# Layer-1 pass: four query rows for each rank in the table, a gathered pair used as it comes

### What does this kernel compute?

```
q = (x @ Wq + bq).reshape(n, H, C)           # H = 8 heads of C = 32
k = (x @ Wk + bk).reshape(n, H, C)
v = (x @ Wv + bv).reshape(n, H, C)
e = (edge_attr @ We).reshape(-1, H, C)
k_j = k[src] + e
v_j = v[src] + e
alpha = jnp.sum(q[dst] * k_j, axis=-1) / jnp.sqrt(jnp.float32(C))
... softmax of alpha over the edges of each dst ...
out = jax.ops.segment_sum(v_j * alpha[:, :, None], dst, num_segments=n)
```

### Which lines change?

The table `q` has four rows for each rank instead of two. A pair that begins at an odd place holds the same query twice, a pair that begins at an even place holds the query of one rank and that of the next. The index of a pair is twice the rank less `same` of its second edge, so the pair comes from DRAM as it is needed. The predicated copies of `edge_pass` and their mask go. In `layer1_tables` each column needs three scatters instead of two (one of a double row, two of single rows), ScalarE writes the scaled query twice in place of VectorE's scaling of a whole group, and GpSimd starts on a column as soon as that column is copied.

```diff
 # edge_pass
-                        ap=c.q_of[:, t:t + 1], axis=0)).then_inc(gq[u], 16)
+                        ap=c.q_of[:, t // 2:t // 2 + 1], axis=0)).then_inc(gq[u], 16)
...
                     copy(at[:, :, 0], mt[:, :, B])
-                    for m in range(B // 2):
-                        nc.vector.copy_predicated(q[:, u, m, D:2 * D], alike[:, u, 2 * m + 1:2 * m + 2].to_broadcast([P, D]),
-                                                  q[:, u, m, 0:D])
                     v.drain()
...
-                nc.scalar.activation(kept[:, u, :], c.same[:, at_], ACT.Copy)
-                nc.scalar.activation(alike[:, u, :], c.same[:, at_], ACT.Copy).then_inc(marked, 1)
+                nc.scalar.activation(kept[:, u, :], c.same[:, at_], ACT.Copy).then_inc(marked, 1)
 # layer1_tables, GpSimd
             for g in range(NG):
-                pool.wait_ge(rows, g + 1)
-                c.alone(pool)
                 for j in range(GT):
-                    for n in range(2):
-                        pool.indirect_dma_start(c.q, bass.IndirectOffsetOnAxis(ap=slots[:, n, g * GT + j:g * GT + j + 1], axis=0),
-                                                qrow[:, g % 2, j, :], None).then_inc(sc[g % 2], 16)
+                    pool.wait_ge(q_copied, g * GT + j + 1)
+                    c.alone(pool)
+                    i = g * GT + j
+                    pool.indirect_dma_start(pairs, at_slot(0, i), twice[:, g % 2, j, :, :].rearrange("p r d -> p (r d)"),
+                                            None).then_inc(sc[g % 2], 16)
+                    for n in range(1, 3):
+                        pool.indirect_dma_start(c.q, at_slot(n, i), twice[:, g % 2, j, 0, :], None).then_inc(sc[g % 2], 16)
 # layer1_tables, VectorE
-            ts(slots[:, 0, :], rank[:], 2.0, 2.0, ALU.mult, ALU.add)
-            ts(slots[:, 1, :], rank[:], 2.0, 1.0, ALU.mult, ALU.add).then_inc(slots_made, 1)
+            ts(slots[:, 0, :], rank[:], 2.0, 1.0, ALU.mult, ALU.add)
+            ts(slots[:, 1, :], rank[:], 4.0, 4.0, ALU.mult, ALU.add)
+            ts(slots[:, 2, :], rank[:], 4.0, 1.0, ALU.mult, ALU.add).then_inc(slots_made, 1)
...
-                nc.vector.tensor_scalar(qrow[:, par], qrow[:, par], float(C) ** -0.5, None, ALU.mult).then_inc(rows, 1)
+                v.sem_inc(rows, 1)
 # layer1_tables, ScalarE, for each column j of a group
+                    if ahead:
+                        turned_rows(g + 1, 1 - par, j)
+                    act.wait_ge(q_biased, g * GT + j + 1)
+                    last = nc.scalar.activation(twice[:, par, j, :, :], qrow[:, par, j, :].unsqueeze(1).to_broadcast([P, 2, D]),
+                                                ACT.Copy, scale=float(C) ** -0.5)
+                    last.then_inc(q_copied, 1)
 # reload_edges
-            nc.vector.tensor_scalar(c.q_of[:], count[:], offs[:, 0:1], None, ALU.add)
+            nc.vector.tensor_scalar(count[:], count[:], offs[:, 0:1], 2.0, ALU.add, ALU.mult)
+            v.drain()
+            nc.vector.tensor_tensor(c.q_of[:], count[:, 0:T:2], c.same[:, 1:T:2], ALU.subtract)
 # build
-    c.kv, c.q = dram("kv", (NI * P, 512)), dram("q", (2 * NI * P + 2, D))
+    c.kv, c.q = dram("kv", (NI * P, 512)), dram("q", (4 * NI * P + 2, D))
```

More of the change, by code:

```diff
@@ L1024, in edge_pass @@
         pb = lambda n: s.enter_context(nc.psum_tensor(f"e1_{n}", [P, 512], FP32))
-        alike = sb("alike", [P, U, B], I32)
         kv, q, ea = sb("kv", [P, U, B, 512]), sb("q", [P, U, B // 2, 2 * D]), sb("ea", [P, U, B, D])
@@ L2002, in layer1_tables @@
         xln, xT = sb("xln", [P, GT, D]), sb("xT", [P, 2, 2, GT * P])
-        start, slots = sb("start", [P, NI], I32), sb("slots", [P, 2, NI], I32)
+        start, slots = sb("start", [P, NI], I32), sb("slots", [P, 3, NI], I32)
         some, rank, zeros, ids = (sb(n, [P, NI]) for n in ("some", "rank", "zeros", "ids"))
@@ L2007, in layer1_tables @@
         qrow, kvrow, srow = sb("qrow", [P, 2, GT, D]), sb("kvrow", [P, 2, GT, 2 * D]), sb("srow", [P, GT, D])
+        twice = sb("twice", [P, 2, GT, 2, D])
         psT = [pb("psT0"), pb("psT1")]
@@ L2011, in layer1_tables @@
             "ld", "vin", "root", "xr", "tr", "tc", "mm", "od", "rows", "st0", "st1"))
-        starts_in, counted, summed, slots_made, numbered, q_free, sc0, sc1, ends_in, turned = (sem(n) for n in (
-            "starts_in", "counted", "summed", "slots_made", "numbered", "q_free", "sc0", "sc1", "ends_in", "turned"))
+        starts_in, counted, summed, slots_made, numbered, twice_free, sc0, sc1, ends_in, turned = (sem(n) for n in (
+            "starts_in", "counted", "summed", "slots_made", "numbered", "twice_free", "sc0", "sc1", "ends_in", "turned"))
+        q_biased, q_copied, q_free = sem("q_biased"), sem("q_copied"), sem("q_free")
         sc = [sc0, sc1]
@@ L2024, in _ @@
             sp.dma_start(c.q[0:1, :], c.zrow[0:1, 0:D]).then_inc(ends_in, 16)
-            sp.dma_start(c.q[2 * NI * P + 1:2 * NI * P + 2, :], c.zrow[0:1, 0:D]).then_inc(ends_in, 16)
+            sp.dma_start(c.q[4 * NI * P + 1:4 * NI * P + 2, :], c.zrow[0:1, 0:D]).then_inc(ends_in, 16)
             sp.sem_inc(st0, 16)
@@ L2042, in _ @@
                            allow_small_or_imprecise_dtypes=True).then_inc(numbered, 1)
-            pool.sem_inc(q_free, 2)
+            pairs = c.q.rearrange("(r two) d -> r (two d)", two=2)
+            at_slot = lambda n, i: bass.IndirectOffsetOnAxis(ap=slots[:, n, i:i + 1], axis=0)
+            pool.sem_inc(twice_free, 2)
             pool.wait_ge(slots_made, 1)
             for g in range(NG):
-                pool.wait_ge(rows, g + 1)
-                c.alone(pool)
                 for j in range(GT):
-                    for n in range(2):
-                        pool.indirect_dma_start(c.q, bass.IndirectOffsetOnAxis(ap=slots[:, n, g * GT + j:g * GT + j + 1], axis=0),
-                                                qrow[:, g % 2, j, :], None).then_inc(sc[g % 2], 16)
+                    pool.wait_ge(q_copied, g * GT + j + 1)
[5 more added lines that the diff above has]
+                        pool.indirect_dma_start(c.q, at_slot(n, i), twice[:, g % 2, j, 0, :], None).then_inc(sc[g % 2], 16)
                 if g:
-                    pool.wait_ge(sc[1 - g % 2], 2 * GT * 16 * ((g - 1) // 2 + 1))
-                    pool.sem_inc(q_free, 1)
-            pool.wait_ge(sc[(NG - 1) % 2], 2 * GT * 16 * ((NG - 1) // 2 + 1))
+                    pool.wait_ge(sc[1 - g % 2], 3 * GT * 16 * ((g - 1) // 2 + 1))
+                    pool.sem_inc(twice_free, 1)
+            pool.wait_ge(sc[(NG - 1) % 2], 3 * GT * 16 * ((NG - 1) // 2 + 1))
         @block.vector
@@ L2103, in step @@
                     o = psO[j % 2]
-                    tt(qrow[:, par, j, :], o[0][:, 0:D], ball[:, 0:D], ALU.add)
+                    tt(qrow[:, par, j, :], o[0][:, 0:D], ball[:, 0:D], ALU.add).then_inc(q_biased, 1)
                     tt(kvrow[:, par, j, 0:D], o[0][:, D:2 * D], ball[:, D:2 * D], ALU.add)
@@ L2117, in _, with root_of, turned_rows, prepare @@
         def _(act):
-            def root_of(g, par):
+            def root_of(g):
                 act.wait_ge(vin, g + 1)
                 nc.scalar.activation(w["rstd"][:], w["rstd"][:], ACT.Sqrt).then_inc(root, 1)
-                for j in range(GT):
[L2122 to L2126, removed]
+            def turned_rows(g, par, j):
+                act.wait_ge(tr, g * GT + j + 1)
+                nc.scalar.activation(xT[:, par, :, j * P:(j + 1) * P],
+                                     psT[j % 2][:, 0:2 * P].rearrange("p (k n) -> p k n", k=2), ACT.Copy).then_inc(tc, 1)
+            def prepare(g, par):
+                root_of(g)
+                for j in range(GT):
+                    turned_rows(g, par, j)
+            def step(g, par, ahead):
+                if ahead:
+                    root_of(g + 1)
+                act.wait_ge(twice_free, g + 1)
+                for j in range(GT):
+                    if ahead:
+                        turned_rows(g + 1, 1 - par, j)
[3 more added lines that the diff above has]
+                    last.then_inc(q_copied, 1)
+                act.wait_ge(q_copied, (g + 1) * GT)
+                act.sem_inc(q_free, 1)
+            act.sem_inc(q_free, 2)
+            over_groups(act, prepare, step)
         @block.tensor
@@ L2705, in build @@
         c.rec, c.sep, c.same = se("rec1", [P, T, 4], I32), se("sep1", [P, T]), se("same1", [P, T])
-        c.q_of = se("q_of", [P, T], I32)
+        c.q_of = se("q_of", [P, T // 2], I32)
         reload_edges(c)
```

### What does the profiler show before the change?

How to read it: one execution, slowest core, us unless ns; L and a number is a source line. 1 busy time by engine, 2 the same in 40 slices (tenths; PEclk the granted TensorE clock), 3 DMA queues, 4 the chain that set the end, 5 groups by cost and what they waited for, 6 DMA issues and landing times. The chain is left out here.

```text
span 6046.0 us, 50172 instructions
## 1 busy us (share of the span) xinstructions
PE 2936.4 (49%) x13052; PEld 2260.7 (37%) x13052; DVE 3951.0 (65%) x6514; ACT 1425.0 (24%) x2575; POOL 3382.1 (56%) x3333
## 2 busy tenths in 40 slices
PE   7423100000000000157888485887777777775777
PEld 5312100000000000145555332666666666664456
DVE  7367777884455454465333353999999999996763
ACT  1123323331333333111222100222222222221220
POOL 0367767777777777543302234777777777773200
PEclk9655555555555555567999797888888888886888
DMA  3033353332353333332322223999999999994114
GB/s 95 34 98 109 117 160 105 104 105 77 116 208 106 113 106 109 94 123 81 98 63 80 69 98 129 293 299 300 299 298 300 298 301 298 301 298 147 58 45 145
DMA packets 286005, 948.92 MB, mean 157 GB/s; under 512 B 78224, under 2 KB 118807, under 8 KB 244308
## 3 DMA queue, kind: packets, MB, share of 16 engines
q0 software_dynamic: 167376, 470.76, 26.7%
q1 hardware_dynamic: 118484, 476.59, 23.8%
HBM read 626.03 MB, written 332.84 MB: 159 GB/s over the span
## 5 line engine op out<-in xcount | busy, mean ns | idle before, releaser
L1240 PE MATMUL e_psE<-e_we,e_eaT 128*128 128x256 f32 x3136 | 936.0, 427 | 359.1 <-ACT e_eaT L1182 182.4
L1098 POOL DMA_INDIRECT e_kv<-kv,rec x784 | 903.7, 1153 | 359.9 <-issue 209.4
L765 POOL DMA_INDIRECT g_g<-t,rec x784 | 782.4, 998 | 277.4 <-issue 277.4
L765 POOL DMA_INDIRECT g_g<-t,dst_of x784 | 745.2, 951 | 259.6 <-issue 258.1
L1240 PEld LDWEIGHTS e_psE<-e_we,e_eaT 128*128 128x128 f32 x3136 | 668.4, 216 | 486.6 <-ACT e_eaT L1182 193.9
L1398 PE MATMUL j_psM<-ident,tail 128*128 128x128 f32 x32 | 7.1, 413 | 1152.0 <-PEq L53 1152.0
L1241 PE MATMUL e_psE<-e_kv,ident 128*128 128x256 f32 x1568 | 514.6, 413 | 0.0
L802 DVE TENSOR_TENSOR_SCAN g_wv<-g_fx,g_wv 128x2176 f32<-128x2176 f32 x98 | 459.0, 4683 | 0.4 <-issue 0.4
L1105 POOL DMA_INDIRECT e_q<-q,q_of x392 | 382.1, 975 | 119.5 <-issue 119.5
L1398 PEld LDWEIGHTS j_psM<-ident,tail 128*128 128x128 f32 x32 | 6.7, 319 | 1152.7 <-issue 1152.7
L942 ACT ACTIVATE g_st<-g_wv 128x2048 f32<-128x2048 f32 x98 | 376.0, 3836 | 0.0
(11 more groups left out here) (512 smaller groups left out, 6633.6 us busy)
## 6 DMA issues: line engine op xcount, KB each, us to landing
state<-e_st SPq DMA_DIRECT2D x98, 1088.0 KB, 6.1
e_ea<-in_edge_attr SPq DMA_DIRECT2D x98, 896.0 KB, 9.4
state_f<-g_st SPq DMA_DIRECT2D x49, 1088.0 KB, 4.3
state_b<-g_st SPq DMA_DIRECT2D x49, 1088.0 KB, 4.2
m_work<-xs SPq DMA_DIRECT2D x119, 128.0 KB, 2.2
ys<-m_work SPq DMA_DIRECT2D x119, 128.0 KB, 1.7
xs<-g_ta SPq DMA_DIRECT2D x28, 512.0 KB
g_g<-t,rec POOLq DMA_INDIRECT x784
```

What stands on the lines that cost most here:

```text
L765: pool.indirect_dma_start(g[:, u, j, :], None, tab, bass.IndirectOffsetOnAxis(ap=at_, axis=0)).then_inc(gat[u], 16)
L1098: pool.indirect_dma_start(kv[:, u, b, :], None, c.kv, bass.IndirectOffsetOnAxis(ap=c.rec[:, t, 1:2], axis=0)).then_inc(gkv[u][b // 4], 16)
L1240: nc.tensor.matmul(half, eaT[:, m, j, k, :], we[:, k, :], start=(k == 0), stop=False)
```

### How long did it take before?

| What | Before |
|---|---|
| Time, median of 3 runs | 6043.19 us (6043.12 to 6046.69) |
| Span of the profiled execution | 6046.0 us |
| DVE busy | 3951.0 us (65%) |
| POOL busy | 3382.1 us (56%) |
| PE busy | 2936.4 us (49%) |
| ACT busy | 1425.0 us (24%) |
| Scatters of `q`, first and last start | 3508.8 to 3722.1 us |
| Gathers of `kv` in the edge pass, first and last start | 3750.9 to 5482.0 us |
| Data moved | 948.92 MB, 157 GB/s over the span |

### Did it help?

The edit saved 2.5% of the run time.

| What | Before | After |
|---|---|---|
| Time, median | 6043.40 us (6043.12 to 6046.69) | 5889.83 us (5886.42 to 5891.41) |
| Ratio, with its 95% interval | | 0.9745 (0.9731 to 0.9758) |
| Span of the profiled execution | 6046.0 us | 5887.5 us |
| First attribute copy `e_at` of the edge pass to its last, 97 steps | 3779.0 to 5500.0 us, 17.74 us a block | 3751.0 to 5344.5 us, 16.43 us a block |
| GpSimd's first to last `kv` gather | 1731.1 us | 1602.8 us |

Both medians are of four runs. The change makes the kernel 2.5% faster, by 154 us. Between the two profiled executions (158.5 us apart), 128.3 us come from the edge pass (the last line of the table) and 20.7 us from the table stage with `reload_edges`: from the load of the zero row of `q` to the first `kv` gather it took 3459.6 to 3750.9 us before and 3454.4 to 3725.0 us after.

The account below looks back on a forecast made before the run. It took VectorE to pace the edge pass, GpSimd as next limit and the DMA engines as a partial brake. From 6043 us it took 105 us for the edge pass and 14 us for the table stage: 5924 us, range 5885 to 5980 us.

Parts of the forecast that it names:

- the 90 to 125 us allowed for it: Edge pass: gain expected once GpSimd, with the same twelve gathers, becomes the next limit; 105 us was then chosen.
- VectorE sets the pace of the edge pass: Edge pass: a block takes 17.85 us on VectorE, and GpSimd waits for it once a block, 1.41 and 1.07 us.
- The copies take 1.45 us of VectorE's chain: Edge pass: the change takes 1.45 us off VectorE's chain in each of 98 blocks, at most 142 us.
- GpSimd becomes the next limit, its spare time is only about 0.9 us a block, and a little more: Edge pass: GpSimd's same twelve gathers limit the gain to 90 to 125 us; slightly more spare time if gathers are less held.
- a partial brake: Edge pass: DMA engines, 97% busy at 300 GB/s but reaching 381, limit the gain only partly; 105 us less.
- the slower end that was thought possible: Edge pass: DMA engines truly full, pairs from the larger table land later, a block 0.4 us longer, 6068 us; slower 0.03.
- about 14 us less: Table stage: scatters follow each column's own copy instead of the whole last group's scaling, saving about 14 us.
- 4 to 6 us of scatters behind the last column: End of the table stage: with three scatters following each column's copy, only some 4 to 6 us stay behind the last.

### Why was the prediction right, and which of its terms were mis-sized?

The main cause: VectorE was what every block of the edge pass waited for, and the four predicated copies, 1.45 us together, stood in its chain. A block went from 17.74 to 16.43 us, 1.31 us less, 128 us over the pass. With the copies and their mask put back into the changed kernel, and nothing else, the time was 6020.7 us instead of 5889.8, 130.9 us more, at 17.75 us a block. No other part of the change in the edge pass shows in the time.

The prediction was 5924 us, in a range of 5885 to 5980 us, with 105 us from the edge pass and 14 us from the table stage. The way of the gain was the one predicted. That the time lies in the range is close: it is 5 us above the lower end, the edge pass alone gave more than the 90 to 125 us allowed for it, and the table stage came near its number by another split.

- **"VectorE sets the pace of the edge pass"** held, before and after. Before, GpSimd waited for it once a block. After, neither waited for the other, so the trace alone could not say which led; with one gather of twelve left out the time stayed at 5889.1 us and GpSimd waited 1.25 us a block again (0.3 us of it is the gap before every gather). So VectorE still leads.
- **"The copies take 1.45 us of VectorE's chain"** was a little large. From the small copy that opens a block to the first product it took 1.68 us with the predicated copies and 0.33 us without, 1.35 us less; the block shrank by 1.31 us.
- **"GpSimd becomes the next limit, its spare time is only about 0.9 us a block, and a little more"** was mis-sized, and it is one of the two steps that made the edge pass 105 instead of 128 us. The wait did shrink to nothing, 0.94 us. But GpSimd's own work shrank too: a `kv` gather took 1157 ns before and 1120 after, a `q` gather 975 and 945, which is 8 x 0.037 + 4 x 0.030 = 0.42 us a block. Only the `q` gathers' part, 0.12 us, comes from the copies' being gone: the one beside them had taken 1.12 or 0.99 us in turn and then took 0.95. Most of the other 0.30 us is the one `kv` gather that starts inside VectorE's product of values and weights (the weighing product): 2.32 us before, 1.97 or 2.13 us after, because it then started later against that product. Together the two come to 1.36 us, just over the 1.31 us that VectorE gave, so GpSimd did not stop the block.
- **GpSimd stands right behind, though.** With one more VectorE product left out, of 1.22 us and with an input in PSUM, the kernel got 31.5 us slower (5921.3 us): a gather was then held for up to 3.06 us and TensorE waited for its rows. With the same product left out and one gather less it took 5792.9 us. Halving the weighing product itself, the one that holds the gather, took 1.07 us off it and gave 88 us (5801.8 us).
- **The DMA engines as "a partial brake"** was wrong, and it is the other step that made the edge pass too small. They were shown 97% busy at 300 GB/s before, 102% at 323 GB/s after, and 102% at 343 GB/s with half the weighing product gone; and with 256 KB a block less to move the time did not fall (5889.1 us). The share as shown did not tell what was left to give. Nothing came either of the slower end that was thought possible, 6068 us with pairs from a larger `q` table landing later: with that table and the copies put back a block took 17.75 us, as with the small table (17.74 us).
- **The table stage, "about 14 us less"**, gave 20.7 us, by another split.
  - Behind the last column the change saved 7.4 us (20.9 us from the last bias addition of a query to the last scatter, 13.5 after), not 14. The prediction left 4 to 6 us of scatters behind the last column. But GpSimd issues the three scatters of a column in 3.8 us while the last columns come every 3.43 us, and one scatter was held for 2.70 us beside an addition of VectorE, so nine scatters were left behind the last copy.
  - The term that the prediction did not have was in front: up to that last bias addition the stage took 241.6 us before and 232.3 after, 9.3 us less. The traces show two parts of it. Between two groups VectorE's bias additions came 0.9 us closer at each of the first five changes of group (11.19 to 10.25 us at the first), 4.4 us in all, where its scaling of a whole group, 1.09 us, had gone to ScalarE. And at the last change of group VectorE no longer waited 4.64 us for GpSimd, which used to give the buffer of the queries back only behind the scatters of a group, while now ScalarE's copy frees it: from the last bias addition of the sixth group to that of the seventh it took 29.8 us before and 25.9 after. Together that is 8.4 of the 9.3 us. No run took the two parts apart, so their causes are read from the traces and not shown by a run.
  - Another 4.6 us lie between the last scatter and the first load of the next stage (11.4 and 6.9 us), and what made that shorter stays open. With GpSimd waiting for whole groups (one run, 5903.5 us) the last scatter started 18 us later and the groups were as short, so the early start pays only behind the last group.

The sum came out 34 us too slow: the measured gain is 1.3 times the predicted one, with 23 us of the difference from the edge pass and 7 from the table stage. The rest lies in stages that the change does not touch.

### What carries over to other kernels?

When work leaves the leading engine, look at what the second engine does beside it: here GpSimd's gathers got 0.42 us a block cheaper, mostly because one of them met a product of VectorE at a later point, and so GpSimd's limit moved away with VectorE's. If two engines end up equal in a trace with no waits between them, take a little off each in turn and see which one moves the time; and expect that a further saving on the leader can cost time when it shifts what the other meets. A share of the DMA engines near 100% did not mean a limit here: the rate rose from 300 to 343 GB/s at about the same share, and the rate in a burst, 381 GB/s in a stretch of 3 us before the change, had hinted at it.

### What did the runs show of the hardware?

A gather or scatter that GpSimd issues is held while VectorE works on a long product or sum of two operands in SBUF. A gather took 0.95 us alone. When one started inside the weighing product it ended 0.81 to 0.83 us after the product, wherever in it the gather had started and however long the product was: it took 2.32 us in the kernel before, 2.13 or 1.97 us in the changed one, 3.06 us where it started 0.04 us into the product, and 1.08 us in one block with the product cut to 1.23 us. Scatters beside the 2.02 us addition to x ended 0.83 and 0.84 us after it; they took 1.98 and 2.70 us. The products with an input in PSUM, of 1.22 us, and the 2.29 us reduction held nothing: gathers inside them took 0.95 us.

The running sums held nothing that can be seen either: each reads two tiles in SBUF for about 0.49 us, and the gathers inside the row of seven took 0.94 to 0.95 us. So two inputs in SBUF alone do not make a hold of this size; whether the length or the kind of the instruction decides, no run here separates.

The Trainium skill, "SBUF — State Buffer", section "Who interferes with whom", has a VectorE instruction with two SBUF inputs contend with a GpSimd instruction that reads SBUF, and none with at most one such input outside the 2-port modes. The weighing product, the addition to x, the products with an input in PSUM and the reduction agree with it, for gathers and scatters whose row numbers lie in SBUF; the running sums, at 0.94 to 0.95 us a gather, do not.

What was not expected is that such hold-ups tie the two engines together without a semaphore. Since the held gather ends 0.82 us behind VectorE's product whenever it started, GpSimd is set back to VectorE's time once a block: in the changed kernel the gather took 1.97 or 2.13 us in turn, block after block, and GpSimd kept VectorE's 16.43 us though it never waited for it. That this is why the two agree is read from these rows; no run took the hold away.
